# Second-half cross attention: queries between the last top-k products, first scores ahead of a projection, score tiles preset by GpSimd

## What was changed

- GpSimd sets all three score tiles (`preset_scores`): once behind the input normalization ahead of `encode_half`, and once in turn 9, behind a wait for the last settled sequence. DVE's memsets L2450 and L2470 are gone.
- In turn 9 PE issues slot 0's cross queries between the two halves of `turned_scores(7)`, and slot 1's behind the second half, ahead of the output products. ACT's `context_queries` is split in the same way.
- In `core_cross(1)` PE waits for `po_done` of all eight sequences and for slot 1's queries, issues `scores(0)`, and only then group 1's transposes and projection and `beside(3)`. Its wait for the projection's addition moves to the third sequence's step, ahead of the outputs that go into banks 6 and 7.
- DVE's `attended_added(1, 7)` moves behind sequence 0's maximum.

```diff
--- before.py
+++ after.py
@@ -823,6 +823,10 @@
                 pool.wait_ge(ln_veps, n)
                 pool.tensor_tensor(rstd[s][:, :], veps[s][:, :], neg_half[:, :], ALU.pow).then_inc(ln_rstd, 1)
 
+            def preset_scores():
+                for t in range(3):
+                    pool.memset(S[t][:, :, :], NEG).then_inc(s_preset, 1)
+
             def merged_turn(b):
                 if 0 <= b < NB:
                     signed_scores(b)
@@ -861,6 +865,8 @@
                         for s in SL:
                             ln_rsqrt(s, NLN + LN_B)
                     if b == NB + 1:
+                        pool.wait_ge(drop_done, NB)
+                        preset_scores()
                         beside(3)
 
             def encode_half():
@@ -1062,12 +1069,16 @@
                     penalties(b, range(0, 6))
                 if old:
                     exponentials(b - 2, 0)
+                if b == NB + 1:
+                    context_queries(1, (0,))
                 if fed:
                     feed(b, 0)
                 if here:
                     penalties(b, range(6, 11))
                 if old:
                     exponentials(b - 2, 1)
+                if b == NB + 1:
+                    context_queries(1, (1,))
                 if fed:
                     feed(b, 1)
                 if here:
@@ -1099,7 +1110,6 @@
                         beside(4)
                         context_keys(1)
                     if b == NB + 1:
-                        context_queries(1)
                         attended_out(1, 6)
                         beside(3)
 
@@ -1189,8 +1199,8 @@
                     act.wait_ge(pk_mm, nth(s, hf * 2 + 1))
                     act.activation(kT_of[hf][s][:, :], bank(CROSS_BANKS[hf][s][0]), ACT.Identity, bias=catt[0][:, 1:2]).then_inc(pk_done, 1)
 
-            def context_queries(hf):
-                for s in SL:
+            def context_queries(hf, slots=SL):
+                for s in slots:
                     hT_copy(s, hf * NTR + TR_B, CROSS_BANKS[hf][s][2])
                     act.wait_ge(pq_mm, nth(s, hf * 2 + 1))
                     act.activation(qT_of[hf][s][:, :], bank(CROSS_BANKS[hf][s][3]), ACT.Identity, bias=catt[0][:, 0:1]).then_inc(pq_done, 1)
@@ -1357,9 +1367,17 @@
                 banks_free(0)
                 if hf == 1:
                     pe.wait_ge(pk_done, nth(0, hf * 2 + 1))
+                    pe.wait_ge(po_done, 2 * NB)
+                    pe.wait_ge(pq_done, nth(1, hf * 2 + 1))
                 scores(0)
                 if hf == 0:
                     cross_queries(1, hf)
+                else:
+                    pe.wait_ge(pk_done, nth(1, 3))
+                    attended_turned(1, 6)
+                    pe.wait_ge(pv_done, nth(1, 3))
+                    attended_projected(1, 7)
+                    beside(3)
                 for b in range(NB + 2):
                     if b == 2:
                         banks_free(1)
@@ -1368,6 +1386,8 @@
                     if b == NB + 1:
                         pe.wait_ge(s_out, hf * NB + NB)
                         project_outputs(0)
+                    if hf == 1 and b == 3:
+                        pe.wait_ge(n_x, NX_AT["project", 1])
                     if b >= 2:
                         outputs(b - 2)
                     if b + 1 < NB:
@@ -1546,12 +1566,16 @@
                     turned_maxima(b - 1)
                 if old:
                     turned_scores(b - 2, 0)
+                if b == NB + 1:
+                    cross_queries(0, 1)
                 if fed:
                     feed(b, 0)
                 if step:
                     attend(b + 1, "attention")
                 if old:
                     turned_scores(b - 2, 1)
+                if b == NB + 1:
+                    cross_queries(1, 1)
                 if fed:
                     feed(b, 1)
                 if old:
@@ -1590,14 +1614,6 @@
                         beside(2)
                     if b == NB - 1:
                         beside(5)
-                    if b == NB + 1:
-                        for s in SL:
-                            cross_queries(s, 1)
-                        pe.wait_ge(pk_done, nth(1, 3))
-                        attended_turned(1, 6)
-                        pe.wait_ge(pv_done, nth(1, 3))
-                        attended_projected(1, 7)
-                        beside(3)
 
             def channel(g, r):
                 w = GROUPS[g][1]
@@ -1775,7 +1791,6 @@
                     cross_queries(0, hf)
                 else:
                     pe.wait_ge(bad_done, 2 * NB)
-                    pe.wait_ge(n_x, NX_AT["project", 1])
                 core_cross(hf)
                 pe.wait_ge(wq_sem, 8)
                 if hf == 1:
@@ -2365,7 +2380,6 @@
                             dve.wait_ge(x_upd, both(s, NUP + LN_B))
                             layer_norm(s, NLN + LN_B)
                 beside(1)
-                attended_added(1, 7)
 
             def encode_half():
                 hf, n0 = 0, 0
@@ -2446,8 +2460,6 @@
                     dve.sem_inc(xin_used[s], 1)
                 if hf == 0:
                     cross_values(hf, 1)
-                for t in range(2):
-                    dve.memset(S[t][:, :, :], NEG).then_inc(s_preset, 1)
                 for b in range(NB + 2):
                     if b < NB:
                         n = hf * NB + b
@@ -2466,8 +2478,8 @@
                         dve.tensor_reduce(smax[b % 2][:, :], S[b % 3][:, :, :], AX.X, ALU.max).then_inc(x_max, 1)
                         dve.wait_ge(x_max, 2 * n + 1 - (b > 0))
                         dve.tensor_scalar(nsm[b % 2][:, :], smax[b % 2][:, :], -RSQRT_DH, None, ALU.mult).then_inc(m_done, 1)
-                    if b == 0:
-                        dve.memset(S[2][:, :, :], NEG).then_inc(s_preset, 1)
+                        if hf == 1 and b == 0:
+                            attended_added(1, 7)
                     if 1 <= b <= NB:
                         cross_sums(hf, b - 1)
                     if b >= 3:
```

## The computation

```
scores  = einsum('bhqd,bhkd->bhqk', q, k) / sqrt(DEPTH)
scores  = where(mask == 0, NEG, scores)
weights = softmax(scores); x = einsum('bhqk,bhkd->bhqd', weights, v)
```

## Baseline

| what | value |
|---|---|
| median of 3 runs | 1457.76 us (1451.19 to 1458.03) |
| the profiled execution | 1452.29 us, span 1450.5 us |
| PE busy | 1045.4 us, 72% |
| DVE busy | 998.1 us, 69% |
| ACT busy | 670.8 us, 46% |
| POOL busy | 478.6 us, 33% |

### One profiled run, no edit

The page is one execution under the profiler, slowest core; times in us unless marked ns, Lnnn a source line. Parts: engine busy times, 40 slices in busy tenths (PEclk is TensorE's granted clock), DMA queues, the critical chain, the costliest instruction groups (busy, mean ns, idle before and its releaser), DMA issues.

```text
span 1450.5 us, 17894 instructions
## 1 busy us (share of the span) xinstructions
PE 1045.4 (72%) x5082; PEld 692.4 (48%) x5082; DVE 998.1 (69%) x3106; ACT 670.8 (46%) x1767; POOL 478.6 (33%) x468
## 2 busy tenths in 40 slices
PE   3887764555466727777584669878899883988999
PEld 2676642323244515555362334333344452766787
DVE  5666668878547778777876876753867858765332
ACT  2444425733166515665413754335776653633322
POOL 4233335602244413444522730033433423221100
PEclk9989976866677858887655889989999895889999
DMA  4100010000000000000001001101111120222343
GB/s 124 30 13 25 29 50 0 1 0 1 0 13 17 14 1 26 5 17 9 1 1 51 1 1 53 50 22 48 51 45 45 47 74 15 74 70 92 113 136 122
DMA packets 41106, 53.88 MB, mean 37 GB/s; under 512 B 6112, under 2 KB 20080, under 8 KB 41008
## 3 DMA queue, kind: packets, MB, share of 16 engines
q1 hardware_dynamic: 40336, 50.80, 11.5%
q0 software_dynamic: 672, 1.98, 0.4%
HBM read 51.71 MB, written 1.05 MB: 36 GB/s over the span
## 4 chain that ended last, share of the span: by engine, by line
PE 42%; DVE 24%; ACT 7%; issue 6%; POOL 5%; DVEq 1%; POOLq 0%; ACTq 0%
PE psum L1663 7%; PE psum L1674 6%; PE psum L1649 6%; PE psum L1406 2%; PE psum L1430 2%; PE psum L1524 2%; PE psum L1388 2%; POOL Wk L680 2%; PE psum L1336 2%; PE psum L1258 2%; PE psum L1478 2%; DVE S L2461 2%; DVE smax L2466 2%; ACT far L988 2%; DVE nmax L2045 1%
## 5 line engine op out<-in xcount | busy, mean ns | idle before, releaser
L2173 DVE TENSOR_TENSOR big<-psum,qe 128x512 f32<-128x512 f32 x106 | 72.9, 688 | 157.5 <-PE psum L1674 75.5
L1134 ACT ACTIVATE qe<-psum 128x512 f32<-128x512 f32 x106 | 62.3, 595 | 127.6 <-PE psum L1663 127.5
L1649 PE MATMUL psum<-big,wexp 128*128 128x256 f32 (+1 forms) x340 | 117.8, 462 | 0.0
L988 ACT ACTIVATE far<-far,half_far,fmul 128x128 bf16<-128x128 bf16 x256 | 102.9, 488 | 22.5 <-DVE hit L1948 22.5
L637 POOL TENSOR_SCALAR veps<-mv 128x4 f32<-128x4 f32 x34 | 8.3, 244 | 291.0 <-DVE mv L1868 291.0
L1961 DVE MAX8 near<-Wk 128x8 f32<-128x128 f32 x512 | 103.0, 275 | 0.0
L735 POOL TENSOR_TENSOR Wk<-Wk,far 128x1024 f32<-128x1024 f32 x32 | 68.2, 2134 | 67.2 <-ACT far L988 67.2
L1258 PE MATMUL psum<-ident,h 128*128 128x128 f32 x172 | 37.5, 347 | 71.0 <-DVE h L1875 47.7
L1649 PEld LDWEIGHTS psum<-big,wexp 128*128 128x128 f32 x340 | 70.0, 206 | 30.5 <-issue 21.9
L1875 DVE TENSOR_SCALAR h<-xs,mv,rstd 128x128 f32<-128x128 f32 x128 | 53.1, 478 | 41.3 <-POOL rstd L639 38.1
L1336 PE MATMUL psum<-ident,Wk 128*128 128x128 f32 x256 | 45.7, 344 | 49.1 <-POOL Wk L680 45.4
(11 more groups left out here) (344 smaller groups left out, 2898.2 us busy)
## 6 DMA issues: line engine op xcount, KB each, us to landing
wexp<-in_mg SPq DMA_DIRECT2D x48, 256.0 KB, 2.6
wexp<-in_mu SPq DMA_DIRECT2D x48, 256.0 KB, 2.9
wexp<-in_md SPq DMA_DIRECT2D x48, 256.0 KB, 3.0
w<-in_aw SPq DMA_DIRECT2D x8, 256.0 KB, 2.9
w<-in_w2a SPq DMA_DIRECT2D x8, 256.0 KB, 2.5
wqkv<-in_aw SPq DMA_DIRECT2D x8, 192.0 KB, 2.2
ctxt<-in_ctx SPq DMA_DIRECT2D x5, 256.0 KB, 5.2
xin<-in_x SPq DMA_DIRECT2D x4, 256.0 KB, 3.0
```

What stands on the lines that cost most here:

```text
L988: ins = act.activation(far[t][:, hd, :], far[t][:, hd, :], ACT.Identity, bias=half_far[:, 0:1], scale=fmul[t][:, hd:hd + 1])
L1649: mm = pe.matmul(bank(4)[:, 0:w], wd[l % 2][:, c + j, :], hid_of[k >= EARLY][k % CH][:, j * w:(j + 1) * w], start=first and j == 0, stop=l ...
L2173: dve.tensor_tensor(hid_of[k >= EARLY][k % CH], bank(U_BANK[k]), sg_of[k >= EARLY][k % 2], ALU.mult).then_inc(hu_done, 1)
```

## Measured

About level: a run takes 0.36% less time than it did.

The median went from 1457.7 us (8 runs, 1451.19 to 1458.72) to 1451.12 us (8 runs, 1446.68 to 1454.32); the ratio is 0.9964, 95% interval 0.9946 to 0.9982. Executions of one kernel differ by 7 us and more, and in most sets the shorter ones had the higher mean granted clock of TensorE (among 30 of before, 1450.87 us at 0.829 and 1458.39 at 0.815).

A forecast was written before the change was run, and what follows sets the result against it. No engine is full; a chain of waits hopping between engines bounds the kernel, with VectorE's memsets on it in both halves. 4.4 - 5.7 - 4.7 made it 6.0 us faster: 1451.8 on the median, range 1442.5 to 1458.5.

The forecast's parts named there:

- T = 1.75: Time of one 128x2048 memset on GpSimd, taken from start-to-start spacing of narrow ones; ends 1.65 and 6.8 us.
- the slow memset: Rival: wide GpSimd memsets in both strings take 3.63 us each, making the kernel 5.3 us slower; chance 0.07.
- Start, loss 4.4: Kernel start: three GpSimd memsets hold up VectorE's four normalizing instructions, so the embedding starts at 23.6; 4.4 us lost.
- the bound of 5.2: Kernel start: the loss in us if VectorE's normalizing gets in only behind all three GpSimd memsets.
- The rival that memsets block nothing: GpSimd memsets do not hold up VectorE: start loses 1.9, half 1 gains 7.1, 10.9 us faster in all; chance 0.22.
- Half 0, gain 5.7: First half's cross stage: without VectorE's memsets, sequence 1's masked copy starts at 218.2 in place of 223.88; 5.7 us won.
- the copies 5.1 apart: First half: the first two masked copies start about 5.1 us apart, the second at 222.6 in the profile after.
- Everything behind hangs on that copy, in order: First half: maximum, GpSimd's subtraction and scaling, and transposes all follow sequence 1's masked copy, whose gain is 5.7 us.
- Half 1, gain 4.7: Second half's cross stage: with new order and no VectorE memsets, sequence 1's copy starts at 782.1, not 786.85; 4.7 us won.
- The forecast's 781.1 for VectorE: Second half: when VectorE would be ready for sequence 1's masked copy, ahead of TensorE's scores at 782.1.
- The rival that the second half keeps nothing: Output products behind slot 1's queries put the first scores back by what the memsets gave: 1456.5 us; chance 0.11.
- The second masked copy of half 1, forecast at 780.9: Sign to look for in the profile after: this copy starts at 780.9, 6.0 us ahead of 786.85.

The follow-up runs named there:

- e1: The changed kernel timed once more with no edit, beside the kernel before: 1453.03 us, ratio 0.9982.
- e4: The changed kernel with both halves' GpSimd memsets moved away from VectorE's normalizing: 1447.17 us, ratio 0.9948 against the kernel before.
- e5: The changed kernel with only the first half's memsets moved away from the normalizing: 1447.02 us, ratio 0.9948 against the kernel before.
- e8: The kernel of e4 plus 20 unused transposes ahead of the first half's query turns: 1445.5 us, ratio 0.9936 against the kernel before.
- e2: GpSimd's memsets alone, with TensorE's order of the kernel before: 1452.16 us, ratio 0.9976 against that kernel.
- e3: TensorE's new order alone, with VectorE's memsets of the kernel before: 1455.92 us, ratio 1.0003 against that kernel.
- e10: The kernel of e8 with the same 20 unused transposes in the second half too: 1444.5 us, ratio 0.9925 against the kernel before.
- e11: The kernel of e4 with unused transposes at three places of the first half, 20, 28 and 28: 1444.09 us, ratio 0.9922 against the kernel before.

## Afterwards

### Why the prediction came out as it did

**The time is close (1451.8 forecast, 1451.12 measured, -6.0 against -5.2 by the ratio), the sum behind it is less so.** A second set of runs gave -2.6 (e1), and that kernel's own stretches add up to -2.2.

- *A memset on GpSimd, T = 1.75 by the spacing*: 1.74 measured, so the slow memset is out. The Trainium skill, Perfetto Trace Analysis, section GPSIMD Engine Instruction, advises to time by start-to-start spacing and not by the reported duration; the trace agrees for the narrow memsets, since sixteen times the reported 0.22 would have been 3.5; for the wide ones the reported 1.81 and the spacing nearly agree.
- *Start, loss 4.4*: 4.8. The size held, the mechanism in its detail did not: not each of the four instructions waited out one memset and slipped in behind it; one waited out all three. That was the bound of 5.2 in the prediction, drawn too far. The rows that it leaned on the earlier trace rows are beside two-input instructions, where four took 4.50.
- *The rival that memsets block nothing* is refuted by the rows of line 1890, and by e4 and e5, which take the collision away and win it back. The Trainium skill, SBUF — State Buffer, section Who interferes with whom, says that a VectorE instruction in a 2-port mode and a GpSimd instruction block each other for a whole instruction, and that one that only writes spares VectorE instructions with two inputs. The 5287 ns agree that a memset shuts the normalizing out, and the two-input instructions at 0.69 beside e4's memsets agree with the exception. But the wait here is three instructions long and not one, and the measurement decides.
- *Half 0, gain 5.7*: 5.5 up to the second copy. The prediction had the copies 5.1 apart; they are 5.7 apart, as the first came 0.44 sooner behind the addition of slot 1's values than costed, and the second 0.14 later.
- *"Everything behind hangs on that copy, in order"* is the step that failed. It let the whole gain reach the end; 2.1 to 4.6 of it was lost over the next six copies. e8 and the windows show by what at the step that all share, 2.1 us: TensorE at 1.2 GHz in place of 2.4. Most of the other 2.5 in the changed kernel's own profile, 2.1, has the same look: the step from the fifth to the sixth copy took 11.25 (9.12 before), with outputs of 1.93 and scores of 2.09 (1.06 and 1.14 before). This term was missing from the sum. What brings the lower clock there is not shown.
- *Half 1, gain 4.7*: 3.8. The missing 0.9 is small sizes, mainly four: the addition that frees bank 4 came 4.75 later, not 4.45; queries from transposes to their end took 3.90, not 3.75; outputs 6.84, not 6.74; and from them to the scores 0.99, not 0.7. (The forecast's 781.1 for VectorE should be 775.3 + 4.8 + 0.63 = 780.7; the later time of TensorE decided, so nothing hung on it.) The order was as forecast: queries, outputs, two small readers, scores, and only then the projection.
- *The rival that the second half keeps nothing* is out: 3.8 are kept up to the second copy. But e2 gets 4.3 there without any new order, and no measured gain can be put down to the order: the prediction credited half 1's gain to the two parts together and never priced the presets alone.

The second masked copy of half 1, forecast at 780.9, stood at 788.94 in the profile: the loop's 4.6, and 2.2 in stretches that no edit touches, make up most of the 8.0.

With the terms as measured in e1 the sum would have been 4.8 - 5.5 + 2.1 - 3.8 + 0.3 = -2.1. Both sets of runs hold it or lie within 0.5 us of it; with the changed kernel's own profile it is +0.4, which neither holds. The 0.41% forecast was thus partly luck: an omitted loss of 2 us or more and runs that vary by 7. Why the first set shows 5.2 and the second 2.6 is not explained beyond that spread; their intervals overlap.

### What to carry to other kernels

Work given to GpSimd is not free because GpSimd is idle: look which VectorE instructions stand beside it, and move it to where none of them waits for it (e5: the first string moved, 4.8 us won at the start; e4: half 1's string beside two-input instructions, which took no longer). A gain at the head of a loop is not a gain at its end: follow the loop's steps one by one, and read the granted clock of each, since TensorE with the same instructions took 1.06 or 1.93 for eight products. Two changes in one should each be priced alone; here the presets alone did as well in time as both together (e2, e1), and the order alone gave nothing (e3).

### What was unexpected of the hardware

A single VectorE instruction lasted 5.29 us beside three back-to-back memsets and 5.66 beside twelve short ones, yet at another place was through after 1.45. And with 20 transposes that nothing uses the turns right behind them were faster (1.09 for eight, at 2.4 GHz) and later ones slower (e8, e10): what grants the higher clock there, and why it was withdrawn in e11 at 249, behind the filler, is not settled by these runs.
